# Feed-forward scales folded into the weights at their conversion, which begins 32 slots earlier

### What does this kernel compute?

```python
def _qlinear(x, wq, scale):
    W = (wq.astype(jnp.float32) - ZERO_POINT) * scale[:, None]
    return jnp.einsum('bsd,hd->bsh', x, W)
gate = jax.nn.silu(_qlinear(x, wq_gate, s_gate))      # HID 1408, DIM 512
up = _qlinear(x, wq_up, s_up)
return _qlinear(gate * up, wq_down, s_down)
```

### What was edited?

The scales become one array of 132 rows of 128 values, one row for each block of the weights. With each piece of raw weights SyncE also loads the piece's rows of scales, spread to all partitions, into xs1 or xs2, which hold no sequence yet; the load of sequence 1 into its buffer waits until all pieces are converted. The conversion becomes one scalar_tensor_tensor that adds -128 and multiplies by the scales. All conversion slots move 32 slots ahead, so that they run from slot -32 to slot 86 and not from 0 to 118. Gate leaves PSUM in one 128x512 instruction per bank, gate times up and the residual of down in one 128x512 tensor_tensor each. Three small loads at the start are gone.

```diff
-RAW, RAW_DVE, RAW_STORE = 7, 5, 6
+RAW_0 = -32
+RAW = 7
+RAW_DVE = 5
+RAW_STORE = 6
...
+        rows = [xs[1 + m][:].rearrange("p c (k t) -> p (c k) t", t=P) for m in range(2)]
...
-                             (wbc, "wbc"), (wd2, "wd2"), (wd2_b, "wd2_b"), (decay, "decay"), (first, "first"),
-                             (s_gate, "s_gate"), (s_up, "s_up"), (s_down, "s_down")):
+                             (wbc, "wbc"), (wd2, "wd2"), (wd2_b, "wd2_b"), (decay, "decay"), (first, "first")):
...
                 sp.dma_start(stage[p % 2][:, 0:n].bitcast(INT32), w["ffn"][:, f:f + n]).then_inc(s_raw[p % 2], 16)
+                sp.dma_start(rows[p % 2][:, 0:n], w["scales"][f:f + n].partition_broadcast(P)).then_inc(s_raw[p % 2], 16)
...
+                        elif b > 0:
+
+                            sp.wait_ge(s["converted"], len(F_PIECES))
                         sp.dma_start(xs[b % NX][:], w["x"][b]).then_inc(s_xs[b % NX], 16)
...
-                        if SLOTS * i + k == RAW * p:
+                        if SLOTS * i + k == RAW_0 + RAW * p:
                             load_raw(p)
-                        if SLOTS * i + k == RAW * p + RAW_STORE:
+                        if SLOTS * i + k == RAW_0 + RAW * p + RAW_STORE:
                             store_raw(p)
...
-                for n, c in enumerate(chunks(idx)):
-                    ins = nc.scalar.activation(h_sb[:, c], bank_of("gate", idx, b)[:, n], ACT.Identity,
-                                               scale=s_gate[:, c:c + 1])
-                ins.then_inc(s["gate_read"], 1)
+                n = len(chunks(idx))
+                nc.scalar.activation(h_sb[:, 2 * idx:2 * idx + n], bank_of("gate", idx, b)[:, 0:n],
+                                     ACT.Identity).then_inc(s["gate_read"], 1)
...
-                for n, c in enumerate(chunks(idx)):
-                    ins = stt(h_sb[:, c], bank_of("up", idx, b)[:, n], s_up[:, c:c + 1], h_sb[:, c], ALU.mult, ALU.mult)
-                ins.then_inc(s["h"], 1)
+                n = len(chunks(idx))
+                h = h_sb[:, 2 * idx:2 * idx + n]
+                tt(h, bank_of("up", idx, b)[:, 0:n], h, ALU.mult, s["h"])
...
-                x = xs[b % NX]
-                for n, c in enumerate((2 * j, 2 * j + 1)):
-                    ins = stt(x[:, c], bank_of("down", j, b)[:, n], s_down[:, c:c + 1], x[:, c], ALU.mult, ALU.add)
-                ins.then_inc(s["r3"], 1)
+                x = half(xs[b % NX], j)
+                tt(x, bank_of("down", j, b)[:], x, ALU.add, s["r3"])
...
-                dve.wait_ge(s_raw[p % 2], 16 * (p // 2 + 1))
-                nc.vector.tensor_scalar(stage[p % 2][:, 0:n], stage[p % 2][:, 0:n].bitcast(INT32), -ZERO_POINT, None,
-                                        ALU.add).then_inc(s["converted"], 1)
+                dve.wait_ge(s_raw[p % 2], 32 * (p // 2 + 1))
+                to = stage[p % 2][:, 0:n]
+                stt(to, to.bitcast(INT32), -ZERO_POINT, rows[p % 2][:, 0:n], ALU.add, ALU.mult).then_inc(s["converted"], 1)
...
-                        if SLOTS * i + k == RAW * p + RAW_DVE:
+                        if SLOTS * i + k == RAW_0 + RAW * p + RAW_DVE:
                             convert(p)
...
-        "s_gate": vec(get(f + "s_gate")), "s_up": vec(get(f + "s_up")), "s_down": vec(get(f + "s_down")),
+        "scales": np.concatenate([np.repeat(get(f + "s_gate").reshape(HC, P), DC, axis=0),
+                                  np.repeat(get(f + "s_up").reshape(HC, P), DC, axis=0),
+                                  np.repeat(get(f + "s_down").reshape(DC, P), HC, axis=0)]),
```

More of the change, by code:

```diff
@@ L226, in build @@
         eps = sb("eps", [P, 2])
-        s_gate = sb("s_gate", [P, HC])
-        s_up = sb("s_up", [P, HC])
-        s_down = sb("s_down", [P, DC])
         decay = sb("decay", [P, DC])
@@ L464, in _ @@
             act.preload_act_table_set(EXP_LN)
-            act.wait_ge(s["weights"], 16 * 13)
+            act.wait_ge(s["weights"], 16 * 10)
             act.wait_ge(s["far"], 1)
@@ L1007, in _ @@
         def _(pe):
-            pe.wait_ge(s["weights"], 16 * 13)
+            pe.wait_ge(s["weights"], 16 * 10)
             pe.wait_ge(s["const"], 1)
```

### What does the profiler show before the change?

One profiled execution on the slowest core, in us unless ns is written; L12 is line 12 of the kernel. 1 busy time (PEld: TensorE's weight loads), 2 busy tenths in 40 slices (PEclk: granted clock), 3 DMA queues, 4 the chain that ended last, 5 costly groups with the idle time before them and its releaser, 6 DMA issues. The chain is left out here.

```text
span 2632.7 us, 38490 instructions
## 1 busy us (share of the span) xinstructions
PE 2441.3 (93%) x13312; PEld 1796.6 (68%) x13312; DVE 2344.6 (89%) x1876; ACT 1796.2 (68%) x3817; POOL 1850.8 (70%) x939
## 2 busy tenths in 40 slices
PE   5658579999999999999999999999999999988888
PEld 4435347777777777777777777777777777756777
DVE  0689999999999999999999999999999999999431
ACT  3666677778776867777786877777686877756231
POOL 3677788786877778786877878687777878666110
PEclk9878789999999999999999999999999999989999
DMA  3768565757666585756657575756658575645333
GB/s 116 215 182 247 162 204 168 215 180 203 190 189 211 159 246 168 219 179 196 203 171 228 160 230 172 211 184 198 196 178 238 171 214 172 198 143 156 108 111 102
DMA packets 252978, 486.47 MB, mean 185 GB/s; under 512 B 30448, under 2 KB 162288, under 8 KB 248688
## 3 DMA queue, kind: packets, MB, share of 16 engines
q1 hardware_dynamic: 252784, 484.02, 61.6%
HBM read 432.78 MB, written 51.12 MB: 184 GB/s over the span
## 5 line engine op out<-in xcount | busy, mean ns | idle before, releaser
L918 POOL TENSOR_TENSOR u<-dx,bcs 128x1024 f32<-128x1024 f32 x512 | 1251.4, 2458 | 146.0 <-DVE ah_ps L710 142.8
L710 DVE TENSOR_TENSOR_SCAN ah_ps<-ah_ps,u 128x1024 f32<-128x1024 f32 x512 | 1171.4, 2288 | 66.9 <-ACT ah_ps L479 54.3
L479 ACT ACTIVATE ah_ps<-delta,neg_a 128x256 f32<-128x256 f32 x2048 | 863.6, 470 | 466.4 <-DVE hc L701 454.4
L1013 PE MATMUL job_ps<-xs,ring 128*128 128x256 f32 x2816 | 661.6, 386 | 2.5 <-DVE xs L701 2.5
L701 DVE TENSOR_TENSOR hc<-ah_ps,bcs 128x1024 f32<-128x1024 f32 x512 | 621.6, 1214 | 7.4
L1013 PEld LDWEIGHTS job_ps<-xs,ring 128*128 128x128 f32 x2816 | 523.8, 190 | 134.0 <-issue 65.5
L1013 PE MATMUL job_ps<-rn,ring 128*128 128x256 f32 x2048 | 500.1, 394 | 13.4 <-issue 7.0
L1013 PEld LDWEIGHTS job_ps<-rn,ring 128*128 128x128 f32 x2048 | 388.8, 195 | 120.2 <-issue 62.6
L1113 PE MATMUL y_ps<-hc,pick 128*32 128x256 f32 x4096 | 346.4, 405 | 97.9 <-DVE hc L701 97.9
L1013 PE MATMUL job_ps<-h_sb,ring 128*128 128x256 f32 x1408 | 327.4, 384 | 1.0 <-DVE h_sb L704 1.0
L918 POOL TENSOR_TENSOR xc<-xc,taps 128x512 f32<-128x512 f32 x192 | 245.2, 1277 | 89.3 <-ACT xc L547 79.2
(11 more groups left out here) (91 smaller groups left out, 2291.8 us busy)
## 6 DMA issues: line engine op xcount, KB each, us to landing
ring<-ffn_d SPq DMA_DIRECT2D x224, 512.0 KB, 4.4
ring<-in_blocks SPq DMA_DIRECT2D x208, 512.0 KB, 5.5
dx<-dx_d SPq DMA_DIRECT2D x512, 128.0 KB, 3.8
delta<-delta_d SPq DMA_DIRECT2D x512, 127.5 KB, 4.0
bcs<-bc_d SPq DMA_DIRECT2D x64, 256.0 KB, 7.7
delta_d<-e_sb SPq DMA_DIRECT2D x16, 1024.0 KB, 6.5
dx_d<-v_sb SPq DMA_DIRECT2D x64, 256.0 KB, 3.7
ring<-ffn_d SPq DMA_DIRECT2D x32, 384.0 KB, 6.8
```

The costliest lines, as they stand in the source:

```text
L479: ins = nc.scalar.activation(ah_ps[k // 2 % 2][:, g], delta[:, e % 2, g], ACT.Exp, scale=neg_a[:, G * e + g, m:m + 1])
L710: nc.vector.tensor_tensor_scan(ah, ah, flat(u[:, v % DEEP]), 0.0, ALU.mult, ALU.add).then_inc(s["scan"], 1)
L918: nc.gpsimd.tensor_tensor(out_, a, b_, op).then_inc(s_out, 1)
L1013: return nc.tensor.matmul(to, lhs, rhs, start=(k == 0), stop=(k == n - 1))
```

### What were the times without the change?

| what | before |
|---|---|
| time, median of 3 runs | 2637.95 us (2636.95 to 2639.77) |
| profiled execution, its own time | 2634.49 us |
| span of the profile | 2632.7 us |
| TensorE matmul busy | 2441.3 us (93%) |
| VectorE busy | 2344.6 us (89%) |
| ScalarE / GpSimd busy | 1796.2 us (68%) / 1850.8 us (70%) |
| DMA, mean | 185 GB/s |
| gate leaving PSUM with its scale, ScalarE | 176 of 473 ns, 128x256 |
| gate times up with its scale, VectorE | 176 of 474 ns, 128x256 |

### What was expected?

The prediction took TensorE to bound the steady stretch and VectorE the filling and draining. Terms of +4, +1.5, +1.5 and -2.5 summed to about +5 us, 2643 us; no range was given, only a rival at 2631 us.

### Faster or slower?

New time over old: 1.0031, so close to no change.

| | before | after |
|---|---|---|
| time, median of 9 runs each | 2637.92 us (2635.83 to 2639.77) | 2645.02 us (2639.74 to 2652.20) |
| span of the profile | 2632.7 us | 2637.9 us |
| TensorE / VectorE busy | 2441.3 / 2344.6 us | 2433.2 / 2347.2 us |
| ScalarE / GpSimd busy | 1796.2 / 1850.8 us | 1775.3 / 1855.6 us |

The ratio is 1.0031 (95% interval 1.0018 to 1.0045): slower. The profiled execution after is the fastest of the nine, so its span shows 5.2 us of the 7.1 between the medians.

The account below looks back on a forecast made before the run.

Parts of the forecast that it names:

- The steady stretch: Where TensorE bounds, busy 597.24 of 600 us: larger reads free VectorE and ScalarE but gain no time.
- moves no end: In the steady stretch, what larger reads of gate, up and down save leaves the kernel's end where it was.
- The draining: At the kernel's end, where VectorE bounds: larger reads take 2 to 3 us off.
- The conversions: While the pipeline fills: 13 two-operand conversions among the scans take about 21 us against 19.6 for 17, 1 to 2 more.
- The first scan: At the start: the chain through SyncE makes it 5 us later, less about 1 us for three loads gone.
- SyncE's order: Ahead of the first scan: the third piece's store precedes delta's and waits for loads and a conversion; part of 5 us.
- that competition: Ahead of the first scan: the next two loads compete with transfers of delta and dx; part of 5 us.
- Three loads fewer at the start: At the start: three loads gone make the first scan about 1 us earlier.
- waits for twice the loads: Twice the loads per piece at 229 GB/s may add 1 to 2 us of waits.
- The rival: SyncE's waits hide, two-operand conversions take 1.2 us, emptier VectorE saves 6 to 8 us in filling and draining: 2631 us.

### Why was the prediction right in size and wrong in its terms?

The measured outcome, 7 us slower, has one main cause: the conversions begun 32 slots ahead. Taken away, with the scales still multiplied in at the conversion, the kernel took 2634.26 us, ratio 0.9989 to the kernel before (0.9973 to 1.0004), against 1.0031 with it (1.0018 to 1.0045): 0.42%, about 11 us. The traces of the two place these: 4.7 us at the first scan, another 3.9 by unit 65, while the pipeline fills, and 3.0 between there and the last scan, which stay unexplained. The larger reads pay about 7 us (alone: ratio 0.9974, 0.9965 to 0.9984), and the dearer conversion with its rows of scales seems to take about 4 of these back (0.9989 less 0.9974; these two intervals overlap).

1. *The steady stretch, forecast at no gain, gave 4 to 5 us.* The lag of the scans shrinks from 14.0 to 9.9 us between unit 65 and the first unit of the last sequence, and the kernel with the reads alone wins 5.3 us in the same stretch. TensorE is full there, but not quite: in twelve sequences it waited 0.3 us for ScalarE's activation of xc, 3.2 us in all, and with the shorter reads of gate on ScalarE that wait is gone. The remaining 1 to 2 us are not explained. The step that failed is "moves no end": 597 of 600 us busy leaves 3, and a wait that returns with each sequence lies in them.

2. *The draining, forecast at 2 to 3 us of gain where VectorE bounds, gave 0.9 there; the larger gain behind it is luck.* The scans of the last sequence, in whose last 100 us VectorE is busy 99.3, take 137.0 us against 137.9 before; the other kernels with the same reads take 135.6 to 137.9, so a gain of 0 to 2.3 us is all that shows. After the last scan, where VectorE is busy only 51 of 183 us, the changed kernel's profile wins 3.8 us at a mean granted clock of 0.98 against 0.95 (1.00 is the higher level, 0.50 the lower). The same code took 188.3 us at 0.94 with the store of one piece moved, and with the reads alone. So the 3.8 us are not the change's. Most of the difference lies in the 30 us that begin 90 us behind the last scan: TensorE is busy 20.6 of them in all three, at 0.94 in the changed kernel and at 0.77 in the two longer ones.

3. *The conversions, forecast at 1 to 2 us more, cost 6.7 us more among the scans* (26.3 us for 13 against 19.6 for 17); the six in the first 22 units alone cost 7.2 us more than the six there before. This is the term that was mis-sized. It was priced by the mean of another instruction with two operands in SBUF, 1620 ns, while the price is no property of the instruction: alone it takes 1.22 us, and beside GpSimd up to 3.37, since it waits until GpSimd's instruction in flight has ended. The trace shows it: started at 143.94 us, with a product of GpSimd that ends at 146.23, it ends at 147.30. All ten conversions of full size that met a GpSimd instruction ended 1.08 to 1.10 us behind it. The Trainium skill says the same on the page "SBUF — State Buffer", section "Who interferes with whom": a VectorE instruction with two SBUF inputs contends with a GpSimd instruction that reads SBUF, and by "SBUF: two separate sides" whichever starts first keeps the pair of ports for its whole length. The trace agrees with both: where a conversion started first, at 174.82, it took 1.21 us, and GpSimd's product that started behind it 3.24 in place of 2.35. Of the 26.3 us 12.5 are waits for GpSimd, of the 19.6 before 9.9.

4. *So the lead saved nothing.* Four of 17 conversions went to idle time, which the prediction counted as four fewer among the scans. But the other 13 came to slots where GpSimd's instructions are met earlier in their run: 2026 ns each, against 1502 ns for 17 with the lead taken away, 26.3 us against 25.5, of which 12.5 and 7.0 are waits for GpSimd. With the same four ahead and all slots moved by 4, the 13 took 22.4 us. And a conversion with one operand, 932 ns at the old slots, took 1644 at the new ones.

5. *The first scan, forecast about 4 us later, came 6.0 later; the reason given first, SyncE's order, was wrong.* The prediction followed delta through SyncE; the first scan waits last for GpSimd, which is held by the stores of dx: its two waits for them grew from 10.2 to 16.2 us, with the DMA engines busy all the time from 75 to 87 us (two thirds of it before). With the third piece's store moved behind the store of delta, delta was stored 1.4 us earlier, but these waits stayed at 16.0 us, the first scan at 96.7 us and the time at 2645.69. With only two pieces ahead the waits were 11.2 us and the first scan came at 91.4 (2636.73 us): the raw weights and scales of the third and fourth piece, 2 MB, move beside delta and dx. The prediction had named that competition too, as the smaller part. Which of their transfers weighs most is not shown. The first scan moves by 1.8 us without any change ahead of it, so the 6.0 is known to about 2 us; against the kernels with two pieces and with none ahead it is 4.3 and 4.7. Three loads fewer at the start won nothing that shows: without the lead the first scan was at 91.04, with the reads alone, which keep these loads, at 91.53.

6. *The sum.* Forecast +4 (first scan), +1.5 (conversions), +1.5 (waits for twice the loads) and -2.5 (draining); read from the profile +6.0 up to the first scan, +8.0 from there to unit 65, -4.1 in the steady stretch, -0.9 in the last sequence's scans and -3.8 behind them. Of the 8.0 the conversions are 6.7; VectorE's own waits for their loads, forecast at 1 to 2 us, came to 0.6 us against 0.4 before. The total of 5 came out near the measured 7 because a cost and a gain were both sized too small: that is luck.

The rival, that the emptier VectorE would carry the time to 2631 us, needed conversions of 1.2 us and a hidden start. Neither held with the lead; the reads alone, with the old conversions, did reach 2629.76.

### What carries over to other kernels?

Work moved into idle time is won only if nothing on the path needs what the move uses: here the idle VectorE ahead of the first scan was free, but DMA was not. When an instruction with two SBUF operands is placed among the work of GpSimd, price it by its own time and what is left of GpSimd's instruction in flight at that slot, not by a mean; moving it by a few slots is then an experiment of its own, worth 3.9 us of VectorE's time here. And when a change has a part that gains and a part that costs, measure the parts alone: the reads by themselves made the kernel 0.26% faster, the whole change made it 0.31% slower.

### What did the runs show of the hardware?

- A 128x1024 conversion from int32 takes 0.68 us with one operand in SBUF and 1.21 to 1.23 us with two, when GpSimd is idle; beside GpSimd the two took up to 2.84 and 3.37 us. The one with a single operand waits for GpSimd too: it ended 0.55 us behind GpSimd's instruction, the one with two 1.08.
- The store of 1 MB of delta and the load behind it were 3.9 to 4.4 us apart alone and 6.7 to 8.2 us apart when 1 MB of other loads had been issued right behind or right ahead of it.
